# Edge sort: positions for two buckets at a time, offsets added by TensorE

## The diff under test

For each pair of buckets DVE writes two masks, with values 4 and 4096 in place of 1, and scans both at once, so that one f32 number holds two running counts. One product picks an edge's pair; PE sums the picked numbers, and DVE afterwards takes the right count out of the packed number by the lowest bit of the bucket. The bucket totals are the last column of each scan, and the separate counting pass is gone. All masks of a list are kept; when its offsets are known, ACT builds two scaled diagonals for each bucket (the offset's low and high part), and PE multiplies them with the stored masks and adds them up in a second PSUM area. For the `dst` list this is interleaved with the first 12 pairs of the `src` list; DVE unpacks the `dst` positions after 14 of the 25 `src` pairs. For the `src` list it follows all pairs. The buffers of the unpacking lie in the masks' memory now.

```diff
+BOTH = (TILES + 1) // 2
+MIDDLE = 14
+LOW_BITS, ONE, SECOND = 11, 4, 4096
...
+        masks = sb("masks", [EP, 2 * BOTH, EC], F16)
+        tail, tail_i = sb("tail", [EP, BOTH], F32), sb("tail_i", [EP, BOTH, 2], I32)
...
+        diag = sb("diag", [EP, 4, 2, EP], F16)
...
+        room = masks[:, :, :].rearrange("p b c -> p (b c)")
+        codes = room[:, 0:ET * CODES].bitcast(BF16).rearrange("p (t f) -> p t f", f=CODES)
+        u1, u2, u3, field = (room[:, ET * (CODES + 2 * k):ET * (CODES + 2 * k + 2)].bitcast(dt)
+                             for k, dt in enumerate((I32, I32, I32, F32)))
+        local = room[:, ET * (CODES + 8):ET * (CODES + 8) + LOCALS * P]
...
+            step(dve.tensor_scalar(shift[t][:, :], tmp_i[:, :], 1, None, ALU.bitwise_and))
+            step(dve.tensor_scalar(tmp_i[:, :], key[:, :], 8, None, ALU.arith_shift_right))
+            step(dve.tensor_copy(both16[t][:, :], tmp_i[:, :]))
...
-            dve.sem_inc(counted[t], 2)
-
-            def count(b, q):
-                dve.wait_ge(counted[t], b + 1)
-                dve.tensor_scalar(mask[:, q, :], hi16[:, :], c.iota[0:EP, bass.ds(b, 1)], 0.0, ALU.is_equal, ALU.add,
-                                  accum_out=tot[:, bass.ds(b, 1)]).then_inc(counted[t], 1)
-            with dve.Fori(0, TILES // 2) as i:
-                count(2 * i, 0)
-                count(2 * i + 1, 1)
-            count(TILES - 1, 0)
-            dve.wait_ge(counted[t], TILES + 2)
-
+                step(dve.tensor_scalar(ptile[:, :], plo[:, :], 8.0, 8.0, ALU.mult, ALU.add))
+                step(dve.tensor_tensor(pay1[:, :], ptile[:, :], tmp_i[:, :], ALU.add))
+
+        def dve_rank(dve, t, first, last):
+
+            def marks(q):
+                if t == "src":
+                    dve.wait_ge(shifted["dst"], 4 * q + 12)
+                for b, one in ((2 * q, ONE), (2 * q + 1, SECOND)):
+                    dve.tensor_scalar(masks[:, bass.ds(b, 1), :].rearrange("p a c -> p (a c)"), hi16[t][:, :],
+                                      c.iota[0:EP, bass.ds(b, 1)], float(one), ALU.is_equal, ALU.mult
+                                      ).then_inc(masked[t], 1)
+
+            def both(q, k, more):
+                dve.wait_ge(masked[t], 2 * q + 2)
+                dve.wait_ge(tailed[t], q + 1)
+                dve.wait_ge(picked[t], q + 1)
+                dve.tensor_tensor_scan(cum[:, k, :], masks[:, bass.ds(2 * q, 1), :].rearrange("p a c -> p (a c)"),
+                                       masks[:, bass.ds(2 * q + 1, 1), :].rearrange("p a c -> p (a c)"), 0.0,
+                                       ALU.add, ALU.add).then_inc(scanned[t], 1)
+                if more:
+                    marks(q + 1)
+                dve.wait_ge(scanned[t], q + 1)
+                dve.tensor_copy(tail[:, bass.ds(q, 1)], cum[:, k, EC - 1:EC]).then_inc(tailed[t], 1)
+                dve.wait_ge(usedhit[t], q + 1)
+                dve.scalar_tensor_tensor(out=hit[:, k, :], in0=both16[t][:, :], scalar=c.iota[0:EP, bass.ds(q, 1)],
+                                         in1=cum[:, k, :], op0=ALU.is_equal, op1=ALU.mult).then_inc(picked[t], 1)
+            if first == 0:
+                dve.sem_inc(picked[t], 2)
+                dve.sem_inc(tailed[t], 2)
+                marks(0)
+            with dve.Fori(first // 2, last // 2) as i:
+                both(2 * i, 0, True)
+                both(2 * i + 1, 1, True)
+            if last == BOTH - 1:
+                both(BOTH - 1, 0, False)
+
+        def dve_offsets(dve, t, bucket_of):
+
+            step = stepper(t)
+            whole, many = float(1 << bits[t]), runs[t]
+            dve.wait_ge(tailed[t], BOTH + 2)
+            step(dve.tensor_copy(tail_i[:, :, 1], tail[:, :]))
+            step(dve.tensor_scalar(tail_i[:, :, 0], tail_i[:, :, 1], 2, 1023, ALU.arith_shift_right, ALU.bitwise_and))
+            step(dve.tensor_scalar(tail_i[:, :, 1], tail_i[:, :, 1], 12, None, ALU.arith_shift_right))
+            dve.tensor_copy(tot[:, :, :], tail_i[:, :, :]).then_inc(totalled[t], 1)
             dve.wait_ge(summed[t], 1)
...
+            step(dve.tensor_copy(off_i[:, 0, :], off[:, :]))
+            step(dve.tensor_scalar(off_i[:, 1, :], off_i[:, 0, :], LOW_BITS, None, ALU.arith_shift_right))
+            step(dve.tensor_scalar(off_i[:, 0, :], off_i[:, 0, :], (1 << LOW_BITS) - 1, None, ALU.bitwise_and))
+            parts = off_parts[:, :, :].rearrange("p (q e) w -> p w q e", e=2)
+            for w, unit in ((0, 1), (1, 1 << LOW_BITS)):
+                for e, one in ((0, ONE), (1, SECOND)):
+                    step(dve.tensor_scalar(parts[:, w, :, e], off_i[:, w, :].rearrange("p (q e) -> p q e", e=2)[:, :, e],
+                                           float(unit) / one, None, ALU.mult))
+            dve.sem_inc(offset[t], 1)
...
-            def mark(b, q):
-                dve.tensor_scalar(mask[:, q, :], hi16[:, :], c.iota[0:EP, bass.ds(b, 1)], None,
-                                  ALU.is_equal).then_inc(masked[t], 1)
-
-            def bucket(b, q):
-                dve.wait_ge(masked[t], b + 1)
-                dve.tensor_tensor_scan(cum[:, q, :], mask[:, q, :], c.zeros[0:EP, :], off[0:EP, bass.ds(b, 1)],
-                                       ALU.add, ALU.add).then_inc(scanned[t], 1)
-                dve.wait_ge(picked[t], b + 1)
-                mark(b + 1, 1 - q)
-                dve.wait_ge(scanned[t], b + 1)
-                dve.wait_ge(usedhit[t], b + 1)
-                dve.tensor_tensor(hit[:, q, :], mask[:, q, :], cum[:, q, :], ALU.mult).then_inc(picked[t], 1)
-            dve.sem_inc(picked[t], 1)
-            mark(0, 0)
-            with dve.Fori(0, TILES // 2) as i:
-                bucket(2 * i, 0)
-                bucket(2 * i + 1, 1)
-            bucket(TILES - 1, 0)
+                step(dve.tensor_copy(bucket_of[0:1, :], psd[0:1, 0:PAIRS]))
+
+                step(dve.tensor_copy(c.whose[:, :], psd[:, 0:PAIRS]))
+
+        def dve_positions(dve, t):
+
+            step = stepper(t)
+            key, oth = keys[t], others[t]
             dve.wait_ge(pos_whole[t], 1)
-            step(dve.tensor_copy(halves(tmp_i[:, :]), ps_pos[0:EP, :, 0:HC]))
+            step(dve.tensor_copy(halves(tmp_i[:, :]), ranks[t][0:EP, :, 0:HC]))
+            step(dve.tensor_scalar(key[:, :], tmp_i[:, :], 2, 1023, ALU.arith_shift_right, ALU.bitwise_and))
...
+            step(dve.tensor_scalar(tmp_i[:, :], tmp_i[:, :], 12, None, ALU.arith_shift_right))
+            step(dve.tensor_tensor(tmp_i[:, :], tmp_i[:, :], key[:, :], ALU.subtract))
+            step(dve.tensor_tensor(tmp_i[:, :], tmp_i[:, :], shift[t][:, :], ALU.mult))
+            step(dve.tensor_tensor(key[:, :], key[:, :], tmp_i[:, :], ALU.add))
+            dve.wait_ge(shifted[t], 2 * TILES + 10)
+            step(dve.tensor_tensor(halves(tmp_i[:, :]), halves(key[:, :]), accs[1][0:EP, :, 0:HC], ALU.add))
...
-            dve_positions(dve, "dst", c.buc_d)
-            dve_positions(dve, "src", c.buc_s)
+            dve_of[0] = dve
+            dve.memset(off[:, :], 0.0).then_inc(beyond, 1)
+            dve.wait_ge(beyond, 5)
+            dve_keys(dve, "dst")
+            dve_rank(dve, "dst", 0, BOTH - 1)
+            dve_offsets(dve, "dst", c.buc_d)
+            dve_keys(dve, "src")
+            dve_rank(dve, "src", 0, MIDDLE)
+            dve_positions(dve, "dst")
+            dve_rank(dve, "src", MIDDLE, BOTH - 1)
+            dve_offsets(dve, "src", c.buc_s)
+            dve_positions(dve, "src")
...
+            def spread_out(t, b, k):
+                act.wait_ge(shifted[t], 2 * b + 2)
+                for w in range(2):
+                    nc.scalar.activation(diag[:, k, w, :], c.ident[0:EP, 0:EP], ACT.Copy,
+                                         scale=off_parts[:, bass.ds(b, 1), w]).then_inc(diagonal[t], 1)
+            for t in ("dst", "src"):
+                act.wait_ge(offset[t], 1)
+                with act.Fori(0, TILES // 4) as i:
+                    for k in range(4):
+                        spread_out(t, 4 * i + k, k)
+                for b in range(TILES // 4 * 4, TILES):
+                    spread_out(t, b, b % 4)
...
+        def add_rank(pe, t, q, k):
+            pe.wait_ge(picked[t], q + 3)
+            for a in range(2):
+                last = pe.matmul(ranks[t][0:EP, a, 0:HC], c.ident[0:EP, 0:EP], hit[:, k, a * HC:(a + 1) * HC],
+                                 start=False, stop=False)
+            last.then_inc(usedhit[t], 1)
...
+        def add_offset(pe, t, b, k):
+            for w in range(2):
+                pe.wait_ge(diagonal[t], 2 * b + w + 1)
                 for a in range(2):
-                    last = pe.matmul(ps_pos[0:EP, a, 0:HC], c.ident[0:EP, 0:EP], hit[:, q, a * HC:(a + 1) * HC],
+                    last = pe.matmul(accs[1][0:EP, a, 0:HC], diag[:, k, w, :],
+                                     masks[:, bass.ds(b, 1), a * HC:(a + 1) * HC].rearrange("p a c -> p (a c)"),
```

(150 more changed lines are left out.)

3 lines of the change are left out of this document (1 added, 2 removed).

## The program it belongs to

```python
# (N, E) = (6250, 100000); src and dst are the edges' two ends
e = leaky_relu(hl[row] + hr[col], negative_slope=ALPHA)
e_max = segment_max(e, row, num_segments=n)
ee = exp(e - e_max[row])
att = ee / segment_sum(ee, row, num_segments=n)[row]
out_h = segment_sum(att[:, :, None] * h[col], row, num_segments=n)
...
xl = x @ W.T
norm = dis[row] * dis[col]
return segment_sum(xl[row] * norm[:, None], col, num_segments=n_nodes)
```

## The kernel as it stood

| what | before |
|---|---|
| device time, median of 3 runs (lowest to highest) | 6682.32 us (6675.53 to 6697.83) |
| the profiled execution's own time, and its span | 6686.1 us, 6684.3 us |
| mean granted PE clock | 0.832 |
| first product in the `dst` pass to its last one | 100.4 to 245.3 us (49 buckets at 2.957 us) |
| first POOL scatter copy (L266) starts | 253.52 us |
| counts of the `src` list start | 260.63 us |
| last DVE step of the place loop (L409) starts | 1115.14 us |
| last DVE step of the stage (L444); last SyncE store (L249) issued, to landing | 1144.73 us; 1145.28 us, 10.2 us |
| PE L480, adding a bucket's product, 320 to 440 us | 66.50 us busy for 163 matmul instructions, clock 0.98 |
| PE L509, 440 columns in f16, four of a turn together | 0.90 us |
| ACT L451, a 128x128 product with a scale | 402 ns |

### Its profile

One profiled execution on the slowest core, in us unless ns is written; L12 is line 12 of the kernel. 1 busy time (PEld: TensorE's weight loads), 2 busy tenths in 40 slices (PEclk: granted clock), 3 DMA queues, 4 the chain that ended last, 5 costly groups with the idle time before them and its releaser, 6 DMA issues. The chain is left out here.

```text
span 6684.3 us, 99078 instructions
## 1 busy us (share of the span) xinstructions
PE 4366.8 (65%) x18579; PEld 2908.9 (44%) x18579; DVE 3867.8 (58%) x9359; ACT 1992.6 (30%) x6721; POOL 3727.1 (56%) x3556
## 2 busy tenths in 40 slices
PE   2369996688878885795455555576655555427991
PEld 1125553466555664563233333345433333424660
DVE  7999998688888887234444444323444444530005
ACT  0018885377777773221000000031000000001221
POOL 0378887377777771474577777503777777021004
PEclk9799998788999986897677888787688887658995
DMA  2000001444444455212433333402333334232213
GB/s 103 0 1 1 1 1 32 121 121 119 120 120 121 118 116 128 70 50 93 128 102 101 103 102 103 76 10 73 103 102 102 103 102 97 90 116 92 77 57 121
DMA packets 451023, 567.88 MB, mean 85 GB/s; under 512 B 198909, under 2 KB 346493, under 8 KB 450709
## 3 DMA queue, kind: packets, MB, share of 16 engines
q0 software_dynamic: 154144, 359.82, 20.4%
q1 hardware_dynamic: 245769, 155.79, 8.1%
q10 hardware_dynamic: 51052, 51.61, 2.3%
HBM read 474.21 MB, written 99.17 MB: 86 GB/s over the span
## 5 line engine op out<-in xcount | busy, mean ns | idle before, releaser
L773 POOL DMA_INDIRECT conv_sent<-t_x,conv_few x1664 | 1627.3, 978 | 656.2 <-issue 459.1
L1530 PE MATMUL conv_sum<-conv_sent,conv_oh 128*128 128x256 f32 x3328 | 1202.5, 524 | 1092.8 <-DMA conv_sent<-t_x,conv_few 671.0
L1530 PEld LDWEIGHTS conv_sum<-conv_sent,conv_oh 128*128 128x128 f32 x3328 | 832.4, 262 | 1462.8 <-DVE acc_conv L1549 1015.4
L1549 DVE TENSOR_TENSOR acc_conv<-acc_conv,conv_sum 128x256 f32 x1664 | 701.4, 422 | 1188.8 <-PE conv_sum L1530 832.6
L861 POOL DMA_INDIRECT attend_rows<-t_h,attend_few x880 | 929.5, 1056 | 335.9 <-issue 272.6
L961 ACT ACTIVATE attend_wr<-attend_rows,attend_wr 128x64 f32<-128x64 f32 x3520 | 863.3, 334 | 3.6
L271 POOL DMA_INDIRECT slots_dst<-sort_few x544 | 703.2, 1293 | 181.5 <-issue 156.0
L787 ACT COPY conv_few<-idx_d 128x4 int32 (+1 forms) x416 | 80.6, 194 | 2079.4 <-DMA conv_sent<-t_x,conv_few 2079.4
L509 PE MATMUL sort_acc<-sort_hot,sort_l 128*128 128x440 f16 x3128 | 646.8, 348 | 0.0
L921 PE MATMUL attend_ps_sum<-attend_wr,attend_oh 128*128 128x260 f32 x1760 | 546.4, 439 | 104.2 <-DVE acc_heads L1067 104.2
L992 DVE TENSOR_REDUCE attend_pmax<-attend_ps_max 128x4 f32<-128x1024 f32 x440 | 536.5, 1220 | 5.3 <-PE attend_ps_max L898 3.3
(11 more groups left out here) (434 smaller groups left out, 6431.7 us busy)
## 6 DMA issues: line engine op xcount, KB each, us to landing
attend_line<-locals SPq DMA_DIRECT2D x110, 256.0 KB, 3.4
conv_sent<-t_x,conv_few POOLq DMA_INDIRECT x1664, 2.8
experts_w<-in_L_ffn_w_dram SPq DMA_DIRECT2D x16, 1024.0 KB, 10.1
attend_rows<-t_h,attend_few POOLq DMA_INDIRECT x880
slots_dst<-sort_few POOLq DMA_INDIRECT x544
slots_in<-zeros SPq DMA_DIRECT2D x1, 8192.0 KB
experts_x<-slots_in SPq DMA_DIRECT2D x8, 1024.0 KB, 5.9
slots_out<-experts_y POOLq DMA_DIRECT2D x8, 896.0 KB
```

Source lines behind the costliest of these rows:

```text
L773: pool.indirect_dma_start(out=ring[:, QUAD * h + k, :], out_offset=None, in_=table[:, :], in_offset=bass.IndirectOffsetOnAxis(ap=few[:, h, ...
L1530: pe.matmul(ps_sum[:, QUAD * (k % 2) + m, 0:D], oh[:, QUAD * k + m, :], sent[:, QUAD * k + m, :], start=True, stop=True).then_inc(scattere ...
L1549: dve.tensor_tensor(here, here, ps_sum[:, QUAD * (k % 2) + m, 0:D], ALU.add).then_inc(added, 1)
```

## A guess before measuring

The sort stage ends with its slower branch, POOL's scatters: 992 + 117 = about 1109 us against 1152, so about 43 us gained, DVE's 120 us mostly spent waiting. Predicted 6639 us, range 6612 to 6665.

## Measured

Faster: a run takes 0.52% less time than it did.

| what | before | after |
|---|---|---|
| device time, median of 5 runs | 6682.9 us | 6651.07 us (6645.9 to 6656.18) |
| ratio to before, 95% interval | | 0.9948 (0.9934 to 0.9963) |
| profiled execution's own time; span | 6686.1; 6684.3 us | 6647.19; 6645.5 us |
| first POOL scatter copy starts | 253.52 us | 217.35 us |
| last POOL scatter starts | 1150.91 us | 1112.96 us |

The kernel is about 32 us (0.5%) faster, within the range of 6612 to 6665 us and 12 us above the predicted 6639 us. (The two profiled executions, from which all views come, happen to lie 39 us apart.) The first view is the end of the sort stage in the timeline of the changed kernel; it answers to the earlier trace rows. Columns: start us, us, engine, line, operation, idle before it.

A forecast was written before the change was run, and what follows sets the result against it.

The forecast's parts named there:

- the prediction's central step: Sort stage: it ends with its slowest branch, so the gain is the smaller of POOL's and DVE's, about 43 us.
- a scan of two mask streams that takes twice its time: DVE's scan takes twice 1.85 us, dst positions come some 70 us late, POOL ends 50 us later: 6730 us; slower, chance 0.04.
- The end of POOL's branch, 1109 us: Sort stage: POOL's scatters end at 992 + 117 = about 1109 us, against 1152 before.
- The `dst` positions at 231 us: Sort stage, DVE's unpacking: positions that POOL's start hangs on stand at 231 us instead of 253.
- the stretch of 14 `src` pairs: Sort stage, before the dst unpacking: 12 src pairs held by PE to about 4.8 us, then two more pairs.
- 84 of POOL's 576 instructions ahead of the place loop, 404 beside it and 88 behind it: POOL's sort-stage instructions split around the place loop, which keeps its 647 us at the slow pace of 125 in 200 us.
- 117 us for the 88 instructions behind the loop, "at the fast pace": End of POOL's branch: 88 instructions after the place loop at the fast pace add 117 us to 992.
- DVE's branch, 120 us: Sort stage: without the counting pass and with scans and products halved, DVE's place loop starts some 120 us earlier.
- the offset sums, put at 40 us: Src list in the open: 49 bucket offsets on PE and ACT at about 0.82 us each, 40 us added to DVE's branch.
- The whole time, 6639 us: Whole kernel: 6639 us, from a gain of about 43 us, range 6612 to 6665 us; chance 0.86 faster.

## Review

### Why the prediction was right, and where it was not

**The main cause.** The sort stage, the only one that was changed, ends with POOL's last scatter, and the gain is POOL's earlier end, not the work that DVE saves. This was the prediction's central step, and it held. POOL's scatters ran from 253.5 to 1150.9 us before and from 217.4 to 1113.0 us after: 897 and 896 us long, only 36 us earlier. The next stage began 40.8 us earlier. DVE's branch gained four times that: with POOL's last 136 scatters left out in both kernels, the stage ended at 1155.3 us before and at 994.0 us after, and the kernel took 6675 and 6520 us. In the changed kernel DVE stands idle for 138.6 us at the stage's end. What was to bring the opposite, a scan of two mask streams that takes twice its time, did not happen: the packed scan took 1.78 us, the single one 1.85 us.

**The end of POOL's branch, 1109 us.** It came at 1113.9 us, but two terms were missed in opposite directions: POOL started 14 us earlier than predicted, and then needed 897 us where 878 had been put. That the sum came within 5 us is in part luck.

- *The `dst` positions at 231 us.* They came at 217 us. The pairs of `dst` ended at 130.4 us (129 predicted), and the unpacking took 10 us. The mis-sized term was the stretch of 14 `src` pairs: 65 us predicted, with 12 of them held by PE to 4.8 us, and 55 us measured (152.0 to 206.9 us). A pair took 3.35 us as on DVE alone, except after a first wait of 4.1 us, and only the last four were held, to 4.0 us. PE starts ahead, and one of its turns (16 f16 matmuls in 2.85 us, then 4 in f32) takes 4.0 us, not 4.8.
- *84 of POOL's 576 instructions ahead of the place loop, 404 beside it and 88 behind it.* They were 53, 404 and 119. Two of the shifts cost nothing: the place loop began 39 us earlier than in the sum, and POOL started 14 us earlier. What cost time was POOL's pace beside the last 11 `src` pairs. The 84 leave some 22 instructions for that stretch (the 76 us behind it hold 62 at the quick pace of 1.22 us, which is 36 in 44 us), and the pace of the kernel before beside its scans, 82 in 120 us, would have given 25. POOL did 12, one for each pair of 3.35 us. The 10 to 13 that are missing cost 12 to 16 us at the quick pace. The missed cause is the form of the scan. Before, its initial value was read from memory, and it took 1.845 us; the packed scan has the constant 0.0, takes 1.78 us, and a POOL scatter that meets it ends only after the two masks behind it (3.05 us instead of 0.96). With only this put back (initial value from a column of zeros) POOL did 21 instructions in 36 us in place of 11, the stage ended 10.2 us earlier, and the kernel took 6636.1 us, 15 us under the changed one, though its scans are slower. POOL did 22 by the end of the pairs, so the form of the scan accounts for 10; why it did not reach the 25 of the earlier pace was not tried. The type of the streams is not the cause: two f16 streams in the kernel before changed nothing (6687.0 us, pace kept), and with an f32 stream in the changed kernel every second scatter still took 2.3 us.
- *117 us for the 88 instructions behind the loop, "at the fast pace".* That is 1.33 us each, while the 36 instructions in 44 us that stand for the fast pace give 108 us. The trace has 14 instructions in the first 29 us behind the loop, beside DVE's unpacking, and the other 105 in the 131 us to the end (1.24 us each). So a sum near 117 us needs the slow stretch beside the unpacking, which the prediction did not name.

The Trainium skill, "SBUF — State Buffer", section "Who interferes with whom", states that a VectorE instruction with two SBUF inputs contends with a GpSimd instruction that reads SBUF, and that the later one blocks fully. For the scan with a constant the trace agrees that the two contend (a scatter stretched from 0.96 to 3.05 us), but not plainly on the order: the scatter had begun 0.5 us before the scan and was held all the same, while the scan kept its 1.78 us. For the same scan, with the same two inputs and its initial value from memory, it does not: the scatters beside it took 1.39 to 1.41 us. Here the measurement decides: two SBUF inputs alone did not make the scan hold back a scatter to its end. For DVE's TENSOR_TENSOR with two SBUF inputs behind the place loop the trace agrees on the order too: the scatter that began 0.9 us after it took 7.48 us.

**The account of POOL's time.** A quick pace of 36 instructions in 44 us gives 704 us for all 576. The place loop adds about 153 us (it takes 647 us, and at 125 instructions in 200 us POOL does 404 there, which would need 494 us at the quick pace), and other delays about 16 us, of which about 12 us fall beside DVE's unpacking behind the loop (15 instructions in 30 us after the change, 16 in 32 us before): there three scatters in both kernels were stretched to between 3.56 and 7.48 us beside DVE instructions of 3.8 to 7.5 us that have two inputs in SBUF. What is left is the slowing beside the scans: some 24 us in 145 us before (82 instructions in 120 us), and 22 us in 37 us after (12 instructions). So the change moved POOL's start by 36 us and left its slowing as it was. A version of the changed kernel that unpacks the `dst` positions after all 25 `src` pairs, both pair loops kept, bears this out: with POOL's start at 252.6 us, as before, and no packed scan beside it, POOL needed 873.5 us (704, 153 and 16), the stage ended 27.7 us earlier than before and the kernel took 6662.0 us.

**DVE's branch, 120 us.** It gained 161 us. Its mis-sized terms: the offset sums, put at 40 us, cost DVE a wait of 31.0 us, as each of their matmuls took 0.17 us (191 in 32.8 us) and they ran under the last small steps; and the `src` pairs ended at 254 us in place of 269. The place loop began at 306 us, not 345; the 15 us of this that are left lie in the small steps between the pairs and the loop, which took 21 us. None of it was worth anything, because POOL ends the stage.

**The whole time, 6639 us.** The sort stage gave 40.8 us, about the 43 predicted. Those 2 us, 8 us of the attention stage and 2 us of the stage ahead of it make up the 12 us by which the prediction was too low. What it left out is the attention stage, whose code is the same: 8.4 us longer in the profile, of which 7.6 us is DVE's idle time ahead of one line. The other forms of the changed kernel have it too (1321.7 to 1325.1 us, but for the one below), against 1311.9 to 1316.6 us in three forms of the kernel before. That an edit to the sort stage can change the attention stage was shown with the two pair loops merged into one and the `dst` positions unpacked behind it (1919 instructions in DVE's program instead of 1948): the attention stage took 1406.3 us. With the same steps in the same order and both loops kept it took 1325.1 us. Why is open; the place of the attention loop in DVE's program is the likely reading. Whether the 8 us come from the same thing was not tried.

### What to carry to other kernels

When two branches of a stage end together, price a change on both: shortening one by 161 us was worth only what it did for the other. The branch that waits for a result, here POOL for the `dst` positions, is helped by when that result comes and by what runs beside it, so measure how each new instruction form slows the engine next to it, not only how long it takes. And when an edit moves the time of stages it doesn't touch, compare the stages' lengths first, and repeat the edit with the program's length unchanged.

### What the runs showed of the hardware that was not expected

- A scan with a constant initial value takes 1.78 us for 782 columns and holds back a POOL scatter that meets it (3.05 us instead of 0.96); with the initial value from memory it takes 1.84 us, and the scatters beside it take 1.4 us. In the packed kernel the slower scan made the kernel 15 us faster, 10 us of it at the end of the sort stage.
- POOL fell into step with the loop beside it: exactly one scatter in every pair of 3.35 us, each one held by the next scan; with the initial value from memory it was two in every pair of 3.41 us.
- Two loops of the sort stage merged into one, with the same steps in the same order (29 instructions fewer in DVE's program ahead of the attention loop), made the attention stage 81 us slower, with 3.4 us of idle issue in each of that loop's turns. The cause is not shown.
